# A macaron layer on one core: low halves of q and k, the normalised input and the deviations change engines in the attention stage

### Which function is being tuned?

```python
x = x + 0.5 * ffn(layernorm(x))      # 8 experts of 512, top 2 by sigmoid gate, gelu
x = x + attn(layernorm(x))           # 16 heads of 8, rotary q and k, causal softmax
x = x + 0.5 * ffn(layernorm(x))

def attn(x):
    q, k, v = split_heads(x @ Wq.T), split_heads(x @ Wk.T), split_heads(x @ Wv.T)
    q, k = rope(q), rope(k)
    scores = where(causal, q @ k.T / sqrt(8), -1e9)
    return merge_heads(softmax(scores) @ v) @ Wo.T

def layernorm(x):
    return (x - mean(x)) / sqrt(var(x) + 1e-5)
```

### Which lines change?

The low halves of q and k (`low`) move from DVE to GpSimd, which runs them behind its deviation of the turn and ahead of the copies of v. The normalised input `xa` moves from DVE to ACT, at the head of a turn, as scale and bias of one activation; the bias is a new value, `shift_s`, that GpSimd makes with two more small operations at the end of each deviation. `idle` goes, so that GpSimd makes every deviation of the stage.

```diff
@@ gpsimd, turn @@
                         if has(3) or has(-2):
                             pool.wait_ge(at["stats"], b + 4)
                             wait(pool, "dev", b + 3)
-                            deviation(pool, st, stats2[:, 1 - par, :, :], [ln_s[:, k, :] for k in range(4)],
-                                      mean_s[:, 1 - par, :], rstd_s[:, 1 - par, :], 4, True).then_inc(at["dev"], 1)
+                            st.did(deviation(pool, st, stats2[:, 1 - par, :, :], [ln_s[:, k, :] for k in range(4)],
+                                             mean_s[:, 1 - par, :], rstd_s[:, 1 - par, :], 4, True))
+                            st.wait()
+                            st.did(pool.tensor_tensor(ln_s[:, 0, :], mean_s[:, 1 - par, :], rstd_s[:, 1 - par, :], ALU.mult))
+                            st.wait()
+                            pool.tensor_scalar(shift_s[:, 1 - par, :], ln_s[:, 0, :], -1.0, 0.0, ALU.mult, ALU.add).then_inc(at["dev"], 1)
+
+                    def low(b, t):
+                        pool.wait_ge(at["hi"], 2 * b + t + 1)
+                        pool.tensor_tensor(q_s[:, par, t, :, 2 * DK:3 * DK], rot[:, t, 0, :, :], q_s[:, par, t, :, 0:DK], ALU.subtract)
+                        pool.tensor_tensor(k_s[:, t, :, DK:2 * DK], rot[:, t, 1, :, :], k_s[:, t, :, 0:DK],
+                                           ALU.subtract).then_inc(at["lo"], 1)
                     rows()
-                    if not idle(b):
-                        deviations()
+                    deviations()
+                    if has(2):
+                        for t in range(2):
+                            low(b + 2, t)
@@ scalar, turn @@
+                    if front:
+                        wait(act, "xaT", b + 2)
+                        act.wait_ge(at["dev"], b + 3)
+                        for t in range(2):
+                            ins = act.activation(xa[:, t, :], x[:, 2 * (b + 2) + t, :], ACT.Identity, bias=shift_s[:, par, t:t + 1],
+                                                 scale=rstd_s[:, par, t:t + 1])
+                        ins.then_inc(at["xa"], 1)
@@ vector, statistics @@
-                    if idle(b):
-                        dve.wait_ge(at["stats"], b + 4)
-                        deviation(dve, st, stats2[:, par, :, :], [ln_w[:, n, 0:4] for n in range(4)],
-                                  mean_s[:, par, :], rstd_s[:, par, :], 4).then_inc(at["dev"], 1)
@@ vector, turn @@
-                    if front:
-                        wait(dve, "xaT", b + 2)
-                        dve.wait_ge(at["dev"], b + 3)
-                        for t in range(2):
-                            ins = dve.tensor_scalar(xa[:, t, :], row(2 * (b + 2) + t), mean_s[:, par, t:t + 1],
-                                                    rstd_s[:, par, t:t + 1], ALU.subtract, ALU.mult)
-                        ins.then_inc(at["xa"], 1)
                     if has(-3):
-                        if not front:
-                            dve.wait_ge(at["dev"], b + 3)
+                        dve.wait_ge(at["dev"], b + 3)
                         after(b - 3, par)
...
-                        if front and n in (8, 9):
-                            low(b + 2, par, n - 8)
```

More of the change, by code:

```diff
@@ L167, in macaron @@
         rstd_s = sb("rstd_s", [P, 2, 4], F32)
+        shift_s = sb("shift_s", [P, 2, 4], F32)
         xo = sb("xo", [P, 2, D], F32)
@@ L223, in sequences @@
                 turn(b, b % 2, lambda k: 0 <= b + k < B, lambda k: (b + k) // 2)
-        def idle(b):
-            return b < -1 or b >= B + 1
         def experts(eng, i):
@@ L1019, in rope @@
                     dve.wait_ge(at["rot"], 2 * b + t + 1)
[L1021 to L1025, removed]
                 def turn(b, par, has, pair):
                     scores, maxima, front, back = has(0), has(1), has(2), has(-1)
-                    if front:
-                        wait(dve, "xaT", b + 2)
+                    if has(-3):
                         dve.wait_ge(at["dev"], b + 3)
-                        for t in range(2):
-                            ins = dve.tensor_scalar(xa[:, t, :], row(2 * (b + 2) + t), mean_s[:, par, t:t + 1],
-                                                    rstd_s[:, par, t:t + 1], ALU.subtract, ALU.mult)
-                        ins.then_inc(at["xa"], 1)
-                    if has(-3):
-                        if not front:
-                            dve.wait_ge(at["dev"], b + 3)
                         after(b - 3, par)
```

### What does the profiler show before the change?

One profiled execution on the slowest core, in us unless ns is written; L12 is line 12 of the kernel. 1 busy time (PEld: TensorE's weight loads), 2 busy tenths in 40 slices (PEclk: granted clock), 3 DMA queues, 4 the chain that ended last, 5 costly groups with the idle time before them and its releaser, 6 DMA issues.

```text
span 862.7 us, 19922 instructions
## 1 busy us (share of the span) xinstructions
PE 615.3 (71%) x6653; PEld 420.9 (49%) x6653; DVE 616.3 (71%) x1426; ACT 363.4 (42%) x767; POOL 498.8 (58%) x868
## 2 busy tenths in 40 slices
PE   0301599999717999999999999951297766767630
PEld 0301398888603455455554554440176555656530
DVE  7999378887557789999999988459755544455436
ACT  1530154454301666666666666640033222232214
POOL 5455677777064455545555423422577777777754
PEclk9999999999865999999999999965579998799975
DMA  8060133334210000001001000000011111111229
GB/s 233 1 194 0 35 78 83 83 86 77 48 40 14 11 22 17 14 14 40 22 16 38 15 2 27 1 26 0 9 44 47 52 52 50 47 51 50 51 81 247
DMA packets 48960, 43.54 MB, mean 50 GB/s; under 512 B 6816, under 2 KB 41920, under 8 KB 48864
## 3 DMA queue, kind: packets, MB, share of 16 engines
q0 software_dynamic: 9536, 19.55, 9.4%
q1 hardware_dynamic: 39328, 22.72, 9.3%
HBM read 25.73 MB, written 16.52 MB: 49 GB/s over the span
## 4 chain that ended last, share of the span: by engine, by line
PE 41%; DVE 28%; POOL 16%; issue 8%; DMA 4%; SPq 1%; ACT 1%; DVEq 0%; POOLq 0%
POOL y_table L461 8%; POOL xs L455 7%; DVE q_s L940 5%; DVE oh_lo L1154 4%; PE bank L730 4%; PE bank L534 3%; PE bank L729 3%; PE bank L715 3%; PE bank L608 3%; PE bank L716 3%; PE bank L717 3%; PE bank L731 2%; PE bank L558 2%; DMA xs<-xn_table,idx 2%; DVE ln_w L257 2%
## 5 line engine op out<-in xcount | busy, mean ns | idle before, releaser
L863 ACT ACTIVATE hid<-bank,b_c 128x256 f32<-128x256 f32 x312 | 122.2, 474 | 280.8 <-PE bank L717 280.8
L455 POOL DMA_INDIRECT xs<-xn_table,idx x156 | 181.1, 1161 | 56.3 <-issue 36.9
L940 DVE TENSOR_REDUCE q_s<-bank 128x2 f16<-128x512 f32 (+1 forms) x192 | 128.6, 692 | 21.4 <-PE bank L543 12.8
L729 PE MATMUL bank<-w_hl,hid_hl 128*128 x624 | 131.9, 232 | 7.6 <-DVE ys L1207 7.1
L780 ACT ACTIVATE hid<-bank 128x512 f32<-128x512 f32 x192 | 112.9, 594 | 52.9 <-PE bank L531 28.0
L730 PE MATMUL bank<-w_hl,hid_hl 128*128 x624 | 129.6, 233 | 0.4
L731 PE MATMUL bank<-w_hl,hid_hl 128*128 x624 | 128.8, 231 | 0.0
L1191 DVE COPY xT<-bank 128x512 f16<-128x512 f16 x78 | 33.1, 425 | 127.4 <-PE bank L704 127.4
L1200 DVE TENSOR_TENSOR hid_hl<-hid,hid_hl 128x1024 f16<-128x1024 f32 x78 | 95.6, 1225 | 2.7
L715 PE MATMUL bank<-xT,w_hl 128*128 128x256 f16 x312 | 92.2, 295 | 5.0 <-DVE xT L1191 4.9
L461 POOL DMA_INDIRECT y_table<-ys,idx x78 | 81.0, 1039 | 23.8 <-issue 22.9
(11 more groups left out here) (207 smaller groups left out, 1406.7 us busy)
## 6 DMA issues: line engine op xcount, KB each, us to landing
y_table<-ys SPq DMA_DIRECT2D x39, 128.0 KB, 1.8
xn_table<-xn_hl SPq DMA_DIRECT2D x8, 512.0 KB, 5.0
w_hl<-y_table SPq DMA_DIRECT2D x16, 256.0 KB, 5.4
xs<-xn_table,idx POOLq DMA_INDIRECT x156, 2.7
x<-in_L_attn_x SPq DMA_DIRECT2D x4, 512.0 KB, 6.2
stage<-in_L_ffn_W SPq DMA_DIRECT2D x2, 1024.0 KB, 7.0
out<-x SPq DMA_DIRECT2D x8, 256.0 KB, 4.0
y_table<-ys,idx POOLq DMA_INDIRECT x78, 2.3
```

The costliest lines, as they stand in the source:

```text
L455: pool.indirect_dma_start(out=xs[:, u, h, :], out_offset=None, in_=xn_table, in_offset=Offset(ap=idx[:, j, 0, h:h + 1], axis=0)).then_inc( ...
L729: pe.matmul(dst, hh[0], w[0], start=(ft == 0), stop=False)
L863: ins = act.activation(hid[:, u, ft, :], bank[2 * u + ft // 2][:, (ft % 2) * TILE:(ft % 2 + 1) * TILE], ACT.Gelu_apprx_tanh, bias=b1_c[:, ...
L940: dve.tensor_reduce(dst, bank[n % 2][:, :].rearrange("p (g k) -> p g k", g=ng), AX.X, ALU.max, negate=True).then_inc(at["max"], 1)
```

### How long did it take before?

| what | value |
|---|---|
| time, median of 3 runs | 865.34 us (861.25 to 866.34) |
| the profiled execution: its own time, and its span | 864.53 us, 862.7 us |
| granted TensorE clock, mean of the span | 0.895 |
| busy share PE / DVE / ACT / POOL | 71% / 71% / 42% / 58% |
| chain that ended last, by engine | PE 41%, DVE 28%, POOL 16%, issue 8% |

### What did the forecast say?

The prediction took a PE-DVE chain ending with the low halves of q and k to bound attention turns; 12.5 us there, 9 plus 2 at the beginning and 3 at the end, called 27, less slack 24, gave 889 us (874 to 902).

### Faster or slower?

Run time went up by 1.6%.

The changed kernel takes 879.13 us (median of 4 runs, 875.45 to 880.79) beside 863.3 us for the kernel before (4 runs): the ratio is 1.0161, with a 95% interval of 1.0116 to 1.0207. The profiled execution took 880.79 us, its span is 879.0 us, and the granted TensorE clock is 0.890 over the span, nearly that of before (0.895).

A forecast was written before the change was run, and what follows sets the result against it.

The forecast's parts named there:

- GpSimd's duration: GpSimd's queue in a steady attention turn: from 396.69 us, deviation, two small operations and four subtractions end at 405.6 to 406.2.
- The steady turn: Attention turn of 17.9 us, said to end with low halves releasing PE's transposes: 0.9 us later, 12.5 us over fourteen turns.
- DVE's relief: Steady attention turns: DVE loses some 1.7 us of work a turn, but GpSimd's starting statistics come no sooner, DVE awaiting PE.
- The rival of the forecast: DVE's 1.7 us set the pace; fourteen turns shorten by 1.3 us, giving 857 us; chance of over 1% faster 0.07.
- The normalised input on ACT: Head of an attention turn: the moved work falls into a gap ahead of the first exponential and costs nothing.
- The beginning: First attention turns: low halves wait for two deviations and four gathers on GpSimd, about 9 us later, 2 more next turn.
- The end: End of the attention stage: one deviation, now on GpSimd, costs another 3 us.
- The sum: Steady turns, beginning and end of the attention stage: together 27 us, less a few of slack, 24 us slower.

### Why was the prediction right in its direction and too high in its sum?

The forecast was a slower kernel at 889 us (874 to 902), 24 us above the time before; the kernel became slower by 15.8 us, to 879.1. The main cause is the one that was named: work that DVE did while GpSimd did other things now stands in GpSimd's serial queue. About 12 of the 15.8 us lie at the two ends of the attention stage, where GpSimd takes 7.1 to 7.4 us for deviations that DVE made in 4.3, and at the beginning has gathers to issue between them. With these deviations alone back on DVE the way from the first statistics to those of turn -1, the third turn that makes statistics, fell from 31.82 to 24.57 us (23.90 before), the closing stretch, from the statistics of turn 12 to the tiles of the second FFN, from 120.00 to 117.26 us (116.39 before), and the kernel to 871.5 us; 3.4 us were lost again in the two turns behind turn -1, for a reason that stays open. The other 3.7 us lie in eleven steady turns: PE waits for GpSimd's low halves of q and k (`low` in the diff) twice in each, 11.6 us in all, where it had waited 2.3 us for DVE's. With two Newton steps taken out of GpSimd's chain, and nothing else, the turn fell from 18.28 to 17.57 us and the kernel to 0.998 of the time before. With the subtractions alone put back on DVE the turn was 17.93 us, that of the kernel before.

Point by point:

- **GpSimd's duration, right within a few per cent.** The chain from GpSimd's first operation behind the statistics to the last low half was put at 8.9 to 9.5 us; it took 8.8, a little below. A subtraction takes 0.42 us there against 0.28 on DVE, 1.5 times, and they follow each other at about 0.38 us. The Trainium skill, GPSIMD Engine Reference, section "4.1 Engine selection", puts elementwise work with two inputs on GpSimd at about twice VectorE's time; the trace agrees in direction, with 1.5 at 128 elements a partition.
- **The steady turn, the step that failed.** It was said that the chain of a turn ends with the low halves of q and k, which release PE's transposes, and so GpSimd's delay, measured from there, came out as 0.9 us a turn, 12.5 us in fourteen turns. In the kernel before, the low halves released only the first of the closing transposes. The last ones, of q with its maxima, waited for DVE's last row maximum, which ended 1.2 us behind the low halves. So the low halves had slack: they came 1.04 us later, the last transposes 0.25 us, and the turn grew by 0.34 us, 3.7 us in the eleven turns measured. From the statistics of turn 0 to those of turn 14, the fourteen turns of the forecast, it is 4.3 us, so that this term was 8.2 us too high.
- **DVE's relief, small, as argued.** DVE lost 1.7 us of work a turn. It was argued that it waits for PE ahead of the statistics, so that they come no sooner; that holds, as DVE waited 19.1 us for PE there in the eleven turns, where it had waited 9.8 before. Behind the statistics it did come to its last maximum sooner, by 0.33 us (8.72 us behind them, 9.05 before). With two Newton steps taken out of GpSimd's chain this came to light, in a turn 0.37 us below that of before. With the normalised input alone taken off DVE the turn stayed at 17.93 us, so that the gain came only when the subtractions had gone too. The rival of the forecast, 1.3 us a turn from a relieved DVE, is not borne out.
- **The normalised input on ACT, right.** It was to fall into a gap ahead of the first exponential. Put back on DVE alone it changes nothing: eleven turns take 201.06 us either way.
- **The beginning, right in kind, too high.** It was put at 11 us (9 until the first low halves, 2 in the turn behind). Up to the statistics of turn 0 it grew by 7.8 us, of which 7.6 us lie ahead of the first low half, behind two deviations and four gathers on GpSimd; the 2 us behind it hardly came.
- **The end, right.** 3 us were expected for the last deviation; the wait for it is 3.0 us longer than the time in which DVE had made it, and the closing stretch grew by 3.6.
- **The sum.** Its terms add up to 26.5 us, called 27, and a few were taken off as slack without being worked out. They happen to offset most of the 3.2 us by which the beginning was too high; what is left between 24 and 15.8 is as large as the error of the steady turns.

### What carries over to other kernels?

When work moves to an engine that does other things in the same turn, cost the engine's whole queue from what releases it to what waits for it, and compare its end with the last thing that the waiting engine needs, not with the end of the moved operation in its old place: the slack between the two is free. A moved operation also stands behind everything that its new queue holds in the first and last rounds of a pipeline; here those few turns cost about 12 us and eleven steady ones 3.7. Relief of a busy engine (91% in the steady turns here) was worth 0.37 us of the 1.7 us taken from it: its busy share alone does not tell what relief gives.

### What did the runs show of the hardware?

- A chain of tiny dependent operations (128x4), one deviation, takes GpSimd 7.1 to 7.4 us (28 operations, four more than DVE's: two of them for the shift) and DVE 4.3 us (24 operations): a step goes at 0.276 us on GpSimd and at 0.196 us on DVE, although the records show 0.20 and 0.16 us of work.
- Where DVE's sum of two SBUF operands met GpSimd's subtraction, both grew. At the beginning, with the deviations of the first turns and of the last back on DVE, the sum took 0.65 us, 0.42 to 0.47 else, and the subtraction beside it 0.60 in place of 0.42 (first rows below). With two Newton steps taken out of GpSimd's deviations the two met in most steady turns: the sum took 0.56 to 0.69 us in twelve of them, and the subtraction 0.60 or 0.61 in ten (one turn in the second rows). The Trainium skill, SBUF — State Buffer, section "Who interferes with whom", says that a DVE instruction with two SBUF inputs contends with a GpSimd instruction that reads SBUF; these rows agree. In the changed kernel they didn't meet: its subtractions took 0.41 to 0.43 us throughout.

```profile
257.93 0.65 DVE L1042 TENSOR_TENSOR rot<-r_a,r_b 128x256 f32<-128x256 f32 x1
...
258.27 0.60 POOL L436 TENSOR_TENSOR k_s<-rot,k_s 128x128 f16<-128x128 f32 x1
```

```profile
420.66 0.57 DVE L1030 TENSOR_TENSOR rot<-r_a,r_b 128x256 f32<-128x256 f32 x1
...
420.91 0.61 POOL L433 TENSOR_TENSOR k_s<-rot,k_s 128x128 f16<-128x128 f32 x1
```

- The granted clock of TensorE in the first turns differs between the profiles: half clock (1.2 GHz) until 292 us with the deviations of the first turns and of the last back on DVE, full clock from 284 us in the kernel before, where one turn took 21.55 and 19.19 us. What decides it is not shown, so that short differences at the beginning of a stage need more than one profile.
